# Stores in 1 MB pieces with two in flight, and loads that wait for all of image 0, in a gated channel kernel

**Profile.** One profiled execution on the slowest core, in us unless ns is written; L12 is line 12 of the kernel. 1 busy time (PEld: TensorE's weight loads), 2 busy tenths in 40 slices (PEclk: granted clock), 3 DMA queues, 4 the chain that ended last, 5 costly groups with the idle time before them and its releaser, 6 DMA issues.

```text
span 204.2 us, 1212 instructions; the slowest of 8 cores (201.4 to 204.2 us)
## 1 busy us (share of the span) xinstructions
PE 132.8 (65%) x354; PEld 65.8 (32%) x354; DVE 72.0 (35%) x82; ACT 72.9 (36%) x89; POOL 4.9 (2%) x11
## 2 busy tenths in 40 slices
PE   1002539999999999999996023999999995000000
PEld 0000424446445446445442003444544541000000
DVE  5920010425234396234392002025369683000000
ACT  0068399554300999600960645300392000000000
POOL 8100000000000000000000000000000000000000
PEclk9999999999999999999999555599999999555555
DMA  6999999999999999999999999999999999999993
GB/s 170 260 347 260 372 311 295 376 299 369 329 361 324 334 343 376 388 363 337 199 331 318 305 321 308 406 400 358 355 350 345 350 364 353 347 347 344 332 362 154
DMA packets 6184, 67.18 MB, mean 329 GB/s; under 512 B 546, under 2 KB 546, under 8 KB 1570
## 3 DMA queue, kind: packets, MB, share of 16 engines
q1 hardware_dynamic: 6176, 67.11, 97.4%
q10 hardware_dynamic: 2, 0.00, 0.0%
HBM read 33.55 MB, written 33.55 MB: 329 GB/s over the span
## 4 chain that ended last, share of the span: by engine, by line
PE 40%; DMA 36%; ACT 4%; DVE 2%; issue 2%; SPq 0%; ACTq 0%; DVEq 0%
PE att L358 35%; DMA img<-x 21%; DMA out<-img 14%; ACT sum_junk L206 3%; PE z_left L332 2%; PE z_left L327 2%; DVE img L280 1%; PE z_left L340 1%; PE z_right L348 1%; ACT prob L218 0%; SPq L145 0%; DVE left_rep L261 0%; DVE prob L273 0%; ACT tanh_q L213 0%; DVE half_q L266 0%
## 5 line engine op out<-in xcount | busy, mean ns | idle before, releaser
L358 PE MATMUL att<-img,prob 128*128 128x512 f32 x256 | 117.4, 616 | 1.0 <-DVE prob L273 1.0
L358 PEld LDWEIGHTS att<-img,prob 128*128 128x128 f32 x256 | 49.7, 198 | 60.0 <-issue 60.0
L206 ACT ACTIVATE sum_junk<-img 128x2048 bf16<-128x2048 f32 x32 | 61.1, 1910 | 19.0 <-DMA img<-x 16.9
L280 DVE SCALAR_TENSOR_TENSOR img<-att,img 128x1024 f32<-128x1024 f32 x32 | 38.9, 1222 | 58.5 <-PE att L358 58.5
L327 PE MATMUL z_left<-band_q,left_rep 128*128 128x256 f32 x16 | 6.8, 539 | 32.3 <-DVE left_rep L261 32.3
L295 DVE TENSOR_SCALAR img<-img,gain 128x4096 f32<-128x4096 f32 x8 | 18.5, 2350 | 0.4
L224 ACT ACTIVATE gain<-z_right,half_bias 128x2 f32<-128x2 f32 x4 | 1.1, 263 | 46.0 <-PE z_right L348 46.0
L327 PEld LDWEIGHTS z_left<-band_q,left_rep 128*128 128x128 f32 x16 | 3.5, 250 | 35.6 <-issue 35.5
L261 DVE TENSOR_SCALAR left_rep<-ones,left_sum 128x128 f32<-128x128 f32 x8 | 2.6, 342 | 26.5 <-ACT sum_junk L206 26.5
L332 PEld LDWEIGHTS z_left<-left_rep,band_q 128*128 128x128 f32 x32 | 6.0, 263 | 0.5
L206 ACT ACTIVATION_READ_ACCUMULATOR sum_junk<-img 128x1 f32 x32 | 6.0, 187 | 0.0
(11 more groups left out here) (18 smaller groups left out, 13.2 us busy)
## 6 DMA issues: line engine op xcount, KB each, us to landing
img<-x SPq DMA_DIRECT2D x16, 2048.0 KB, 31.4
out<-img SPq DMA_DIRECT2D x14, 2048.0 KB, 29.7
out<-img SPq DMA_DIRECT2D x4, 1024.0 KB, 31.9
taps_row<-conv ACTq DMA_DIRECT2D x1, 0.0 KB
```

The costliest lines, as they stand in the source:

```text
L206: nc.scalar.activation(sum_junk[:, :], img[:, n % SLOTS, FIRST_TILE[side] + t, s * SUM:(s + 1) * SUM], ACT.Copy, accum_out=into[:, t, s:s ...
L280: nc.vector.scalar_tensor_tensor(xl, att[:, (n * G + g) % GBUF], 1.0, xl, ALU.add, ALU.mult)\
L358: att_mm = nc.tensor.matmul(att[:, group % GBUF, d, :], prob[:, n % 2, c, d * P:(d + 1) * P], img[:, n % SLOTS, c, g * GC:(g + 1) * GC], s ...
```

**Starting point.**

| what | value |
|---|---|
| time, median of 3 runs | 206.03 us (205.43 to 206.09) |
| the profiled execution's own time | 205.84 us |
| its span, slowest core | 204.2 us (cores: 201.4 to 204.2) |
| PE busy | 132.8 us (65%) |
| DVE busy | 72.0 us (35%) |
| ACT busy | 72.9 us (36%) |
| image queue, share of 16 DMA engines | 97.4% |
| bytes moved by a core, mean rate | 67.18 MB, 329 GB/s |
| loads: count, size, median to landing | 16 of 2048 KB, 31.4 us |
| stores | 14 of 2048 KB, 29.7 us; 4 of 1024 KB, 31.9 us |

**Task.**

```python
xl, xr = jnp.split(x, 2, axis=1)
g = jnp.mean(xl, axis=(2, 3)).reshape(N, 1, Ch)
q = jax.nn.sigmoid(_conv1d(g, w_q, b_q))[:, 0, :]
qk = q[:, :, None] * q[:, None, :]
qk = jax.nn.softmax(qk.reshape(N, Ch * Ch), axis=-1).reshape(N, Ch, Ch)
value = xl.transpose(0, 2, 3, 1).reshape(N, H * W, Ch)
att = jnp.einsum('npc,ncd->ndp', value, qk).reshape(N, Ch, H, W)
x1 = xl * att
gl = jnp.mean(xr, axis=(2, 3)).reshape(N, 1, Ch)
al = jax.nn.sigmoid(_conv1d(gl, w_loc, b_loc)).reshape(N, Ch, 1, 1)
x2 = xr * al + xr
return jnp.concatenate([x1, x2], axis=1) + x
```

**Modification.** All left stores carry two groups (1 MB), all right stores half a tile (1 MB). Ahead of every store but the first two, SyncE waits until the last store but one has landed. All loads of the fourth image wait for every store of image 0.

```diff
     def left_pieces(n):
-        step = (2 if n == N - 1 else 4) * GC
+        step = 2 * GC
+        return [(lo, lo + step) for lo in range(0, HW, step)]
+
+    def right_pieces(n):
+        step = SUM
         return [(lo, lo + step) for lo in range(0, HW, step)]
...
+            in_flight = []
+            def keep_step(n, stored):
+                if len(in_flight) >= 2:
+                    sp.wait_ge(in_flight[-2], 16)
+                in_flight.append(stored)
+
             def store_left(n):
                 for (lo, hi), stored in zip(left_pieces(n), left_stored[n]):
                     sp.wait_ge(left_done, n * G + hi // GC)
+                    keep_step(n, stored)
                     sp.dma_start(out_p[n, :, 0:T, lo:hi], img[:, n % SLOTS, 0:T, lo:hi]).then_inc(stored, 16)
             def store_right(n):
                 for t in range(T):
                     sp.wait_ge(right_done, n * T + t + 1)
-                    sp.dma_start(out_t[n, T + t], img[:, n % SLOTS, T + t, :]).then_inc(right_stored[n][t], 16)
+                    for (lo, hi), stored in zip(right_pieces(n), right_stored[n][t]):
+                        keep_step(n, stored)
+                        sp.dma_start(out_t[n, T + t, :, lo:hi],
+                                     img[:, n % SLOTS, T + t, lo:hi]).then_inc(stored, 16)
...
                 if n + SLOTS < N:
-                    for stored in left_stored[n]:
+                    for stored in left_stored[n] + sum(right_stored[n], []):
                         sp.wait_ge(stored, 16)
                     load(n + SLOTS, "left")
-                    for stored in right_stored[n]:
-                        sp.wait_ge(stored, 16)
                     load(n + SLOTS, "right")
```

More of the change, by code:

```diff
@@ L112, in gated_channel_kernel @@
         left_stored = [[sem(f"left_stored_{n}_{i}") for i in range(len(left_pieces(n)))] for n in range(N)]
-        right_stored = [[sem(f"right_stored_{n}_{t}") for t in range(T)] for n in range(N)]
+        right_stored = [[[sem(f"right_stored_{n}_{t}_{i}") for i in range(len(right_pieces(n)))]
+                         for t in range(T)] for n in range(N)]
         diag_zeroed = sem("diag_zeroed")
@@ L170, in _ @@
                 if n + SLOTS < N:
-                    for stored in left_stored[n]:
+                    for stored in left_stored[n] + sum(right_stored[n], []):
                         sp.wait_ge(stored, 16)
                     load(n + SLOTS, "left")
-                    for stored in right_stored[n]:
-                        sp.wait_ge(stored, 16)
                     load(n + SLOTS, "right")
             for n in range(N):
-                for stored in left_stored[n] + right_stored[n]:
+                for stored in left_stored[n] + sum(right_stored[n], []):
                     sp.wait_ge(stored, 16)
```

**Forecast.** The prediction took the DMA engines to bound the kernel. It added 2.5 us for a drain and 2.5 us for store-piece turnaround to 206.0 us, near 211, and predicted 210.5 us, range 204 to 218.

**Outcome.** Slower: a run takes 1.0% more time than it did.

The changed kernel took 208.36 us (median of 6 runs, 207.45 to 209.08), the kernel before 206.17 us (6 runs): a ratio of 1.0102, with a 95% interval of 1.0077 to 1.0127. It is slower by about 2.1 us. The profiled execution took 207.93 us, its slowest core spans 206.3 us.

A forecast was written before the change was run, and what follows sets the result against it.

The forecast's parts named there:

- Transfers bound the kernel, and only bytes per microsecond count: Whole kernel: DMA engines are the limit, each core moves 67.18 MB in any order; earlier stores or less waiting gain nothing.
- A drain of 2 to 3 us without transfers, once: Between image 0's last store landing and the fourth image's first load: one stretch without transfers, 2 to 3 us.
- 0.1 us lost on each of some 26 pieces, 2.5 us in all: Store pieces without loads beside them: turnaround nearly fits behind the other piece, losing 0.1 us each, 2 to 3 us.
- Separating stores from loads could give back about 3 us: Mixed stretch 93 to 109 us: 286 GB/s rising to 350 returns about 3 us, time about 204 us; faster given 0.25.
- The compute of the last image starts at about the same time: Fourth image: compute starts about when it did before, its left load keeping its place in the order of bytes.

**Why the forecast had the direction right and about twice the size.**

The forecast was 210.5 us (its sum gives 211), 4.5 us slower; the kernel took 208.36 us, 2.1 us slower. The main cause of these 1.02% is one wait. Because all loads of the fourth image wait until the last store of image 0 has landed, every core's transfers run dry once, near 104 us. With that wait put back as it was, and the 1 MB pieces and the limit of two kept, the kernel took 206.64 us beside 206.56 for the kernel before, a ratio of 1.0005 (0.9984 to 1.0026). With the wait alone added to the kernel before, it took 207.88 us, 1.0069 (1.0042 to 1.0096).

That price is one of the slowest core. Averaged over all executions, the mean of the eight cores' spans is 203.5 us for the kernel before, 203.7 for the changed kernel and 203.8 with the wait alone; the slowest core's is 205.0, 206.7 and 206.4. Neighbouring cores (0 and 1, 2 and 3, and so on) end 3.2 us apart in the changed kernel and 1.8 before. The forecast asked only what one core moves per microsecond, and had no term for cores drifting apart.

- *Transfers bound the kernel, and only bytes per microsecond count.* Right as far as it goes. The stores landed in 6.0 us in place of about 30, with the drain and without it, and that moved nothing by itself.
- *A drain of 2 to 3 us without transfers, once.* Right in kind, and near in size only by luck: two errors offset each other. The idle time was larger: a DMA share of 0.68 over 16 us on the slowest core, 5.1 us. A drain that brought nothing in return, put in between the fourth image's left and right loads, cost 4.0 us. But this one brought something, which the forecast had left out of its sum: added alone to the kernel before, it cost 1.4 us.
- *0.1 us lost on each of some 26 pieces, 2.5 us in all.* This is the step that failed. With the pieces and the limit but without the drain the kernel lost 0.1 us in all, and by the interval 0.5 at most. Two pieces under way move 1.05 MB each 3.0 us. The share did fall (1.01 to 0.97 from 145 to 171 us), but the rate hardly: 347 GB/s against 352. In that stretch the engines were not the limit, so a little idle time of theirs was nearly free: storing alone from 100 to 102 us, core 5 of the changed kernel moved 434 GB/s at a share of 1.04. The Trainium skill gives about 358 GB/s as a core's share of HBM when both cores of a pair stream (HBM Reference, Specifications (TRN2)); the eight-core mean from 130 to 190 us, stores alone but for the last loads, is 357 GB/s before and 355 after and agrees with it. From 80 to 90 us, where stores take over from loads, the mean before was 387, above that share.
- *Separating stores from loads could give back about 3 us.* Named as the way to the other side, and half right. In the kernel before, the rate sinks for about 6 us where the stores of image 0 give way to the fourth image's loads, although the DMA share is 1.0. After the change, over 96 to 102 us, the eight cores moved 307.6 GB/s in place of 218.5, which is 0.53 MB or 1.5 us at 355 GB/s. It was a gain that belonged in the sum and not only among the rivals.
- *The compute of the last image starts at about the same time.* Right: its first left tiles' sums begin at 122.2 us against 121.1.

The Trainium skill puts most of a DMA's fixed cost of about 2 us, fitted for transfers issued by GpSimd, into the wait for the write to be confirmed (DMA: Bandwidth & Descriptors, Anatomy of one DMA). No run here splits the gap into such parts; what the trace shows is the whole, at most 135 GB/s in each 2 us on the slowest core from 102 to 108 us.

Two things stay open. The wait alone cost 1.4 us and the pieces with the limit alone 0.1, 1.5 of the 2.1 us. The changed kernel stands at 1.0102 (1.0077 to 1.0127), the drain without the limit of two at 1.0067 (1.0044 to 1.0090). The two intervals overlap and come from two measurements, so whether the limit costs some 0.3% beside a drain, and nothing without one, is not settled. From 80 to 90 us the changed kernel's cores had a share of 0.92 and 370 GB/s where before they had 1.03 and 387; without the limit it is 1.03 and 382, so the limit makes that dip. But the kernel with the waits put back has the same dip (0.92 and 369) and lost nothing.

Why the drain drives the cores apart is open too. In the changed kernel's profile the core of each neighbouring pair that issued its fourth image's loads first also ended first (core 3 loads at 101.77 and ends at 201.6 us; for core 2 it is 104.48 and 205.2), and from 100 to 102 us, each by its own time, core 2, still storing, moved 422 GB/s and core 3 stood at 16. That fits one core using what the other leaves idle. The order is the same in the kernel before, though, where the pairs end closer together, and no run kept the cores in step.

**What to carry to other kernels.**

Ask of each added wait whether it empties the queue: an empty queue left the engines idle for 4 to 5 us here, while a shallow one that always holds a second 1 MB piece costs nothing that could be measured. Read the GB/s beside the DMA share, since a stretch at full share with 200 GB/s is as much of a loss as an idle one, and a stretch at 0.95 share and full rate is none. Before pricing a wait, look at what runs badly in the place where the wait will be, because part of the idle time may be paid for by it: a drain cost 4.0 us where it replaced nothing, and 1.4 us where it replaced a slow stretch. And look at all cores: the average core lost 0.2 us by the change, and the slowest, which sets the time, 1.7 us.

**What the runs showed of the hardware.**

When the cores began to load beside their last stores of image 0, the rate fell for about 6 us: on the slowest core of the kernel before from 369 to about 200 GB/s at a DMA share near 1.0. Loads of other cores are enough for it, as far as one execution of each kernel shows: with the waits put back, core 2 fell from 340 to 188 GB/s at 98 us, having issued only stores until 102.23, and with every core's loads held back, as in the changed kernel, it moved 320 GB/s there by the same program. The Trainium skill says that the two cores of an HBM domain share its bandwidth (HBM Reference, Specifications (TRN2)), which fits one core's loads being felt by another; why the rate sinks when loads begin, no run here shows.
